# Feed-forward one segment behind the attention instead of two, and new orders for the first four steps and the last

## The chip, the cores and the metric

One Trainium2 chip, all 8 of its cores; each core takes one batch element and runs the same program on its own. The metric is the device time of the slowest core in microseconds.

## The reference

Each batch element x has 4096 rows of 1024 values; the attention works on 16 segments of 256 rows and carries a memory from one to the next.

```python
xn = layernorm(x)
# attention, per segment, 8 heads of 64
q, k, v = xn @ Wq, xn @ Wk, xn @ Wv
sq = elu(q) + 1
att_mem = sq @ mem / (sq @ z)
mem, z = mem + sk.T @ v, z + sum(sk)          # sk = elu(k) + 1
att = sigmoid(betas) * att_mem + (1 - sigmoid(betas)) * softmax(q @ k.T / 8) @ v
# feed-forward
real = xn @ cos(theta + theta_noise)          # 1024 x 1024
imag = xn @ sin(phi + phi_noise)              # 1024 x 1024
y = x + att @ Wo + sqrt(real**2 + imag**2)
```

## The kernel before

Each core loops over 16 segments of 256 rows, and each loop step mixes work of several segments on TensorE: attention of segment i, the q, k and v projections of segment i + 1, the layernorm of segment i + 2, and the feed-forward and output projection of segment i - 2. The order inside a step is a string of short names: `q`, `k`, `v` are projections, `s` scores, `p` transposed scores of the first three segments, `a` the read of the memory, `av` attention times v, `w` output projection, `c` and `e` the cosine products of the first and second 128 rows, `d` and `g` the sine products, `mg` the square root by logarithm and exponential, `fin` the last addition and the store. A mark behind a name takes it from a segment earlier (`-`) or later (`'`). The names F0 to F3 compute the cosine and sine weights on ScalarE, two passes each (F0 and F1 cosine, F2 and F3 sine), from theta, phi and their noise, 16 MB that arrive by DMA while the first steps run; no feed-forward product can begin before its weights stand. Steps -1 to 3 have orders of their own, steps 4 to 14 share `full`, step 15 is `last`, and since the feed-forward lags by two segments a step `final` does that of segment 15 alone. The engines wait for each other by semaphores, each in the order of its own queue.

Of the kernel before, what the change touches and what calls it, by code (L numbers as in the profile page):

```python
# [8 lines left out]
BF16 = mybir.dt.bfloat16  # L9
AF = mybir.ActivationFunctionType  # L10
# [6 lines left out]
NKT = D // 128  # L17
LAG = 2
TURN = 4
TP = 3  # L20
NXT = LAG + 3
NAT = LAG + 2
# [50 lines left out]
def build_nc():  # L73
# [57 lines left out]
    ffv = stg[1][:, :].bitcast(BF16)  # L131
    rr = [sbt(f"rr{u}", [128, 1024], BF16)[:, :] for u in range(2)]
    ii = [ffv[:, 2048 + 1024 * u:3072 + 1024 * u] for u in range(2)]
# [4 lines left out]
    omg = sbt("omg", [128, 512], BF16)  # L138
    m_sb = sbt("m_sb", [128, 256], BF16)
    nm = sbt("nm", [128, 16], F32)  # L140
# [24 lines left out]
    d_k = [slot("d_k0"), slot("d_k1")]  # L165
    d_m = slot("d_m")
    d_c = [slot(f"d_c{i}") for i in range(4)]
# [13 lines left out]
    def dunit():  # L181
        k = dn[0] % 2
        dn[0] += 1
        return k
# [34 lines left out]
    load_x(0)  # L219
    for n in range(3):  # L220
        load_w(n)
    T["betas"] = sp.dma(lambda e: e.dma_start(lns[:, 0:512], bet_d[0:1, :].broadcast_to([128, 512])), d_c[1])
    load_w(3)
    load_x(1)
# [20 lines left out]
    def gates():  # L245
        act.after(T["betas"])
        a = act.put(lambda e: e.activation(lns[:, 0:512], lns[:, 0:512], AF.Exp, scale=-1.0), sig=True)
        dve.after(a)
        b = dve.put(lambda e: e.tensor_scalar_add(lns[:, 0:512], lns[:, 0:512], 1.0), sig=True)
        dve.after(b)  # L250
        c = dve.put(lambda e: e.reciprocal(lns[:, 512:1024], lns[:, 0:512]), sig=True)
        dve.after(c, T["pool0"])
        dve.put(lambda e: e.tensor_scalar(omg[:, :], lns[:, 512:1024], -1.0, 1.0, ALU.mult, ALU.add))
        g4 = lns[:, 512:1024].rearrange("p (j r c) -> p j r c", r=2, c=64)
        gt3 = gt[:, :].rearrange("p (j c) -> p j c", c=65)
        dve.put(lambda e: e.tensor_copy(gt3[0:64, :, 0:64], g4[0:64, :, 0, :]))
        T["g"] = dve.put(lambda e: e.tensor_copy(gt3[64:128, :, 0:64], g4[64:128, :, 1, :]), sig=True)
        pe.after(T["zin"], T["pool0"])
        z = pe.put(lambda e: e.matmul(MEM[:, :], ones_r[:, :], zinit[:, :], start=True, stop=False,
                                      skip_group_check=True), sig=True)  # L260
        dve.after(z, T["g"])
        T["mz", 0] = dve.put(lambda e: e.tensor_tensor(mz[:, :], MEM[:, :], gt[:, :], ALU.mult), sig=True)
# [249 lines left out]
    def shift_rows(a):  # L512
        pe.after(T["mhl", a], m1free[0])
        for u in range(2):
            t = pe.put(lambda e, u=u: e.transpose(M1[0:80, 128 * u:128 * u + 128], mhl[:, 80 * u:80 * u + 80],
                                                  ident[:, :]), sig=(u == 1))
        T["mT", a] = t
        rows = qA[64:80, :].rearrange("p (h c) -> p h c", h=8)
        if a <= LAG:
            act.after(t, T.get(("ST", a - 1)))  # L520
            T["m", a] = m1free[0] = act.put(lambda e: e.activation(
                rows, M1[64:80, 0:256].unsqueeze(1).broadcast_to([16, 8, 256]), AF.Identity), sig=True)
            return
        dve.after(t, T.get(("m", a - 1)))
        T["msb", a] = m1free[0] = dve.put(lambda e: e.tensor_copy(m_sb[64:80, :], M1[64:80, 0:256]), sig=True)
        sp.after(T["msb", a], T.get(("ST", a - 1)))
        T["m", a] = sp.dma(lambda e: e.dma_start(rows, m_sb[64:80, :].unsqueeze(1).broadcast_to([16, 8, 256])), d_m)

# [118 lines left out]
    def ff_mm(f, u, w, n):  # L647
        half, kh = n // 2, n % 2
        w_b, dst, nm_ = ((cos_b, rr[u], "rr"), (sin_b, ii[u], "ii"))[w]
        if n == 0:  # L650
# [9 lines left out]
        if n == 3:  # L660
            T["ffd", f] = t
            act.after(t, T.get(("ss", f - 1, u)), T["fw", 7] if w else None)
            T[nm_, f, u] = dfree[k] = act.put(lambda e: e.activation(dst, Dp[k][:, :], AF.Square), sig=True)  # L663

    def magnitude(f, u):
        xs = xr_sb[f % 2][:, 1024 * u:1024 * u + 1024]
        dve.after(T["rr", f, u], T["ii", f, u], T.get(("ln_last",)))
        T["ss", f, u] = dve.put(lambda e: e.tensor_tensor(ss[:, :], rr[u], ii[u], ALU.add), sig=True)  # L668
        act.after(T["ss", f, u], T["pool0"], T.get(("fin_last",)))
        T["ln", f, u] = act.put(lambda e: e.activation(lns[:, :], ss[:, :], AF.Ln, bias=cb[:, 2:3]), sig=True)  # L670
        T["ln_last",] = T["ln", f, u]
        act.after(T["ln", f, u])
        T["mg", f, u] = act.put(lambda e: e.activation(lns[:, :], lns[:, :], AF.Exp, scale=0.5), sig=True)  # L673
# [14 lines left out]
    def fstream(part):  # L688
# [7 lines left out]
        else:  # L696
# [7 lines left out]
           "elk": ("b", k_elu), "cp": ("b", copies), "n": ("b", sk_natural), "vg": ("b", v_gate),  # L704
           "n-": ("a", sk_natural), "vg-": ("a", v_gate), "lnsc": ("c", ln_scale), "lnsh": ("c", ln_shift), "ldx": ("c2", load_x), "ldr": ("f1", load_xr),
           "ldr0": ("f", load_xr)}
    for n in range(4):
# [7 lines left out]
        ops[f"v{n}-"] = ("a", v_mm, n)  # L715
        for tag, shift in (("f0", "-"), ("f", ""), ("f1", "'")):
            ops[f"w{n}" + shift] = (tag, wo_mm, n)
# [4 lines left out]
    for u in range(2):  # L722
# [8 lines left out]
        ops[f"t{u}-"] = ("b", transp, u)  # L731
        for tag, shift in (("f0", "-"), ("f", ""), ("f1", "'")):
            ops[f"mg{u}" + shift] = (tag, magnitude, u)
            ops[f"fin{u}" + shift] = (tag, finish, u)

    def step(i, order):
        seg = {"a0": i - 1, "a": i, "b": i + 1, "c": i + 2, "c2": i + 4,
               "f0": i - LAG - 1, "f": i - LAG, "f1": i - LAG + 1}
        for name in order.split():
            if name[0] == "F":  # L740
                for m in range(2 * int(name[1]), 2 * int(name[1]) + 2):
                    fsine(m)
                continue
            if name[0] == "L":
# [5 lines left out]
            tag, fn, *args = ops[name]  # L750
            if 0 <= seg[tag] < NSEG and not (name == "ldr" and i < LAG):
                fn(seg[tag], *args)

    full = """d0 mg1- d1 x1- d2 s0 d3 k0 st0 k1 k2 k3 st1 s1 lnsc q0 fin1- elk z1 q1 q2 q3 a0 lnsh c0 c1 a1 af0 t0 c2 c3
        s2 af1 w0 z0 mg0 mu w1 v0 v1 n elq v2 v3 t1 s3 w2 vg w3 z2 g0 z3 g1 av0 g2 g3 e0 x0 fin0 e1 ldr
        ldx e2 e3 av1"""
    enter = "q0 q1 q2 q3 st0 st1 lnsc k0 k1 k2 k3 lnsh af0 af1 cp ldx"
    first = """s0 t0- t1- elk- q0 n- q1 W4a s1 elq- st0 q2 q3 W5d L0 s2 st1 k0 k1 s3 sh lnsc k2 k3 a0 sr v0- v1- a1
        v2- v3- mu vg- p0 lnsh af0 v0 elq p1 af1 v1 elk p2 t0 v2 p3 v3 cp ldx av0 t1 n av1 F0 L1 vg x0"""
    second = """s0 q0 x1- q1 s1 st0 q2 q3 s2 st1 k0 k1 s3 sh lnsc k2 k3 a0 sr v0 a1 v1 mu lnsh af0 p0 elq v2 p1 af1  # L760
        elk v3 p2 t0 p3 cp ldx t1 av0 n av1 F1 vg x0"""
    third = """s0 q0 x1- q1 q2 s1 st0 q3 k0 k1 s2 k2 k3 F2 c0 s3 sh c1 c2 c3 sr ldr0 a0 v0 v1 a1 st1 v2 mu
        lnsc elq v3 e0 elk e1 p0 e2 lnsh af0 e3 p1 af1 w0 w1 t0 p2 w2 w3 t1 p3 cp ldx ldr av0 av1 n F3 vg x0"""
    fourth = """q0 s0 q1 q2 st0 x1- st1 q3 d0- d1- d2- lnsc s1 lnsh d3- k0 k1 k2 z0 a0 k3 g0- z1 mg0- a1 mu g1- g2- g3- s2
        c0 fin0- mg1- c1 c2 af0 c3 z2 v0 av0 v1 v2 fin1- v3 elq t0 w2 s3 w3 d0 elk d1 d2 d3 g0 af1 z3 ldx
        x0 n g1 g2 ldr g3 vg w0 mg0 w1 t1 fin0 e0 e1 av1 e2 e3"""
    last = """c0 s0 c1 c2 c3 z0 d0 mg1- a0 d1 s1 x1- d2 z1 d3 w0 fin1- s2 w1 g0 g1 s3 g2 g3 mg0 z2 z3 e0 e1 e2 av0 ldr
        e3 w2 a1 fin0 w3 mg1 c0' c1' c2' c3' av1 d0' d1' d2' x1 d3' fin1 w0' mg0' w1' g0' g1' g2' g3'
        fin0' e0' e1' x0 e2' e3' w2' w3'"""
    final = "mg1- ldr0 c0 c1 c2 c3 fin1- d0 d1 d2 d3 w0 w1 w2 w3 mg0 e0 e1 e2 e3 fin0 g0 g1 g2 g3 mg1 fin1"  # L770

    for u in range(2):
        ln_stats(0, u)
        ln_scale(0, (u,))
        ln_shift(0, (u,))
        ln_affine(0, u)
        transp(0, u)
    wcast(0, act)
    wcast(1, dve)
    gates()  # L780
    wcast(2, act)
    wcast(3, act)
    load_x(2)
# [7 lines left out]
    step(NSEG - 1, last)  # L791
    step(NSEG + LAG - 1, final)

# [50 lines left out]
```

How the kernel before makes its waits and increments, by code:

```python
    def run(self, eng):  # L59
        for is_wait, a, b in self.items:
            if is_wait:
                eng.wait_ge(a, b)
            else:
                li = a(eng)
                if b is not None:
                    li.then_inc(b[0], b[1])
```

## Time and profile before

| | before |
|---|---|
| time, median of 3 runs | 594.26 us (594.20 to 594.52) |
| time of the profiled execution | 596.22 us |
| its span, slowest core (cores: 589.8 to 594.2) | 594.2 us |
| TensorE busy | 535.5 us, 90% |
| VectorE busy | 374.7 us, 63% |
| ScalarE busy | 354.5 us, 60% |
| share of TensorE in the chain that ended last | 83% |

The span is that of the slowest core by the profiler; the device time is a little above it. The busy shares are averages over stages with different limits. TensorE's wait that is longest in total is for the first layernorm, 14.9 us in two waits, the longest of 10.6 us.

### The profile page before, as it was taken

To read this page: it belongs to the slowest core of one execution; us is meant where nothing else is said; L and a number is where in the kernel's file an instruction comes from. 1 tells how busy PE (TensorE), PEld (TensorE's weight loads), DVE (VectorE), ACT (ScalarE), POOL (GpSimd) and SP (SyncE) were. 2 spreads that over 40 slices of the span, in tenths; PEclk is the share of its full clock that TensorE was granted. 3 is DMA by queue.
4 is the path that set the end of the run, shared out by engine and by line. 5 is a ranking of instruction groups with operands and counts; after the bars stand their busy time and mean duration, and the time that the engine had idled before them with its cause. 6 is when DMAs were issued, how large, how long until landed. Compare 5 with 4: busy or idle time off the path is not lost.

```text
span 594.2 us, 10933 instructions; the slowest of 8 cores (589.8 to 594.2 us)
## 1 busy us (share of the span) xinstructions
PE 535.5 (90%) x3947; PEld 297.0 (50%) x4007; DVE 374.7 (63%) x606; ACT 354.5 (60%) x492; POOL 20.2 (3%) x31
## 2 busy tenths in 40 slices
PE   0578696997999999999999999999999999999994
PEld 0455454644546464555546464646464645544441
DVE  3546484656567767576757676776867674655632
ACT  1425476697856567475747475757565674647534
POOL 1012230100000000000000000000000000000000
PEclk9968988898999999999999999999999999999998
DMA  7999999973275667766677667677677575545341
GB/s 192 286 334 269 283 272 228 251 183 135 72 174 146 132 205 143 213 124 216 115 187 151 162 175 146 200 132 222 109 215 131 135 142 142 108 138 129 133 150 71
DMA packets 131237, 103.30 MB, mean 174 GB/s; under 512 B 108001, under 2 KB 111074, under 8 KB 131186
## 3 DMA queue, kind: packets, MB, share of 16 engines
q1 hardware_dynamic: 126306, 84.79, 56.4%
q0 software_dynamic: 4880, 17.83, 12.3%
q8 instruction: 32, 0.52, 0.4%
q14 instruction: 19, 0.16, 0.1%
HBM read 59.08 MB, written 16.78 MB: 128 GB/s over the span
## 4 chain that ended last, share of the span: by engine, by line
PE 83%; ACT 5%; DVE 4%; issue 3%; DMA 3%; SPq 1%; DVEq 0%; ACTq 0%
PE pd L656 35%; PE pd L362 19%; PE pd L636 9%; PE pd L451 9%; PE pm L477 4%; DMA cos_b<-wk 3%; PE pm L591 3%; ACT PT L578 1%; PE pm L540 1%; DVE nm L484 1%; PE pm L572 1%; PE pmem L558 1%; DVE t L599 1%; DVE st L312 1%; ACT Pn L492 0%
## 5 line engine op out<-in xcount | busy, mean ns | idle before, releaser
L656 PE MATMUL pd<-sin_b,xnT 128*128 128x512 bf16 x486 | 116.5, 379 | 1.5 <-ACT lns L670 0.2
L656 PE MATMUL pd<-cos_b,xnT 128*128 128x512 bf16 x495 | 115.6, 379 | 2.1 <-issue 1.8
L484 DVE TENSOR_REDUCE nm<-pm 128x4 f32<-128x1024 f32 x64 | 78.3, 1223 | 60.3 <-PE pm L477 60.2
L492 ACT ACTIVATE Pn<-pm,nm 128x256 bf16<-128x256 f32 x208 | 81.3, 477 | 24.4 <-DVE nm L484 24.1
L656 PEld LDWEIGHTS pd<-cos_b,xnT 128*128 128x128 bf16 x512 | 47.7, 98 | 55.4 <-issue 0.9
L656 PEld LDWEIGHTS pd<-sin_b,xnT 128*128 128x128 bf16 x512 | 47.1, 98 | 53.6 <-issue 3.0
L362 PE MATMUL pd<-xnT,wq_b 128*128 128x256 bf16 x512 | 68.2, 295 | 2.7 <-DVE wq_b L216 1.8
L362 PE MATMUL pd<-xnT,wk_b 128*128 128x256 bf16 x512 | 63.6, 285 | 3.3 <-ACT wk_b L214 3.3
L663 ACT ACTIVATE rr<-pd 128x1024 bf16<-128x1024 f32 x32 | 32.7, 1020 | 54.8 <-PE pd L656 54.8
L636 PE MATMUL pd<-wo_b,aT 128*128 128x512 bf16 x243 | 62.1, 380 | 0.8 <-ACT v L457 0.2
L362 PEld LDWEIGHTS pd<-xnT,wq_b 128*128 128x128 bf16 x512 | 52.3, 106 | 16.3 <-issue 7.4
L451 PE MATMUL pd<-wv_b,xnT 128*128 128x512 bf16 x252 | 60.0, 385 | 0.3 <-issue 0.2
L362 PEld LDWEIGHTS pd<-xnT,wk_b 128*128 128x128 bf16 x512 | 51.6, 102 | 15.3 <-issue 5.1
L663 ACT ACTIVATE stg<-pd 128x1024 bf16<-128x1024 f32 x32 | 33.0, 1030 | 40.8 <-PE pd L656 40.8
L670 ACT ACTIVATE lns<-ss,cb 128x1024 f32<-128x1024 bf16 x32 | 36.9, 1154 | 31.7 <-DVE ss L668 31.7
L645 DVE TENSOR_TENSOR xr_sb<-pd,xr_sb 128x1024 f32<-128x1024 f32 x32 | 39.1, 1221 | 14.7 <-PE pd L636 14.7
L678 DVE TENSOR_TENSOR xr_sb<-xr_sb,lns 128x1024 f32<-128x1024 f32 x32 | 38.6, 1205 | 9.5 <-ACT lns L673 9.5
L312 DVE BATCH_NORM_STATS2 st<-x_sb 128x6 f32<-128x512 f32 x64 | 39.9, 679 | 6.8 <-DMA x_sb<-x 6.8
L597 DVE RECIPROCAL rd<-pm 128x8 f32<-128x8 f32 x32 | 6.6, 208 | 56.2 <-PE pm L591 56.2
L451 PEld LDWEIGHTS pd<-wv_b,xnT 128*128 128x128 bf16 x256 | 24.7, 99 | 28.0 <-issue 1.1
L673 ACT ACTIVATE lns<-lns 128x1024 f32<-128x1024 f32 x32 | 33.8, 1057 | 2.9
L636 PEld LDWEIGHTS pd<-wo_b,aT 128*128 128x128 bf16 x256 | 22.1, 98 | 26.9 <-issue 5.1
(96 smaller groups left out, 502.7 us busy)
## 6 DMA issues: line engine op xcount, KB each, us to landing
x_sb<-x SPq DMA_DIRECT2D x32, 512.0 KB, 9.0
xr_sb<-x SPq DMA_DIRECT2D x16, 1024.0 KB, 6.8
y<-xr_sb SPq DMA_DIRECT2D x32, 512.0 KB, 3.0
xr_sb<-wq SPq DMA_DIRECT2D x2, 1024.0 KB, 12.1
cos_b<-wk SPq DMA_DIRECT2D x2, 1024.0 KB, 17.6
sin_b<-wv SPq DMA_DIRECT2D x2, 1024.0 KB, 18.5
stg<-th POOLq DMA_DIRECT2D x2, 1024.0 KB, 11.7
stg<-thn POOLq DMA_DIRECT2D x2, 1024.0 KB, 14.0
```

Source lines behind the costliest of these rows:

```text
L312: lambda e, o=o, k=k: e.bn_stats(st6[:, 12 * u + 6 * k:12 * u + 6 * k + 6], xs[:, o:o + 512]),
L362: t = pe.put(lambda e, kt=kt: e.matmul(Dp[k][:, 256 * mt:256 * mt + 256], w_b[:, 512 * kt + 128 * mt:512 * kt + 128 * mt + 128], xt[:, 256 ...
L451: t = pe.put(lambda e, kt=kt: e.matmul(Dp[k][:, 512 * u:512 * u + 512], xt[:, 256 * kt + 128 * u:256 * kt + 128 * u + 128], wv_b[:, 512 * ...
L484: T["nm", a] = m0free[0] = dve.put(lambda e: e.reduce_max(nm[:, o:o + 4], M0[:, :].rearrange("p (g c) -> p g c", c=256), axis=AX.X, negate ...
L492: t = act.put(lambda e, h=h, g=2 * bank + sl: e.activation(Pn[u][:, 256 * h:256 * h + 256], M0[:, 256 * g:256 * g + 256], AF.Exp, bias=nm[ ...
L636: t = pe.put(lambda e, ft=ft: e.matmul(Dp[k][:, 512 * half:512 * half + 512], aT[f % NAT][:, 256 * ft + 128 * u:256 * ft + 128 * u + 128], ...
L645: T["r1", f, u] = dfree[k] = dve.put(lambda e: e.tensor_tensor(xs, Dp[k][:, :], xs, ALU.add), sig=True)
L656: t = pe.put(lambda e, kt=kt: e.matmul(Dp[k][:, 512 * half:512 * half + 512], xt[:, 256 * kt + 128 * u:256 * kt + 128 * u + 128], w_b[:, 1 ...
L663: T[nm_, f, u] = dfree[k] = act.put(lambda e: e.activation(dst, Dp[k][:, :], AF.Square), sig=True)
L670: T["ln", f, u] = act.put(lambda e: e.activation(lns[:, :], ss[:, :], AF.Ln, bias=cb[:, 2:3]), sig=True)
L673: T["mg", f, u] = act.put(lambda e: e.activation(lns[:, :], lns[:, :], AF.Exp, scale=0.5), sig=True)
L678: T["fin", f, u] = dve.put(lambda e: e.tensor_tensor(xs, xs, lns[:, :], ALU.add), sig=True)
```

## The change

The feed-forward lags by one segment instead of two: in step i it is that of segment i - 1, and the step `final` is gone, its segment being taken into `last`. The first four orders are written anew: cosine products of the first segment stand in the second step, those of the second in the third, and the sine products of the first three segments in the fourth; the output projections move with them. The buffer of the squared cosine product (`rr`) is doubled, one for even and one for odd segments. The entrance takes betas as one row instead of a copy in each of 128 partitions, computes the sigmoid on that row, splits it into three bf16 parts, and spreads it over the partitions by three matmuls with a row of ones. Names `Z` in the orders are matmuls on nothing that is used (`keep_busy`, twice the number of matmuls that is named). The shift rows of segments past the third, a branch that no order reached, go out. The order `full` is the same, written on one line.

```diff
-LAG = 2
+LAG = 1
 TURN = 4
 TP = 3
-NXT = LAG + 3
+NXT = 5
...
-    rr = [sbt(f"rr{u}", [128, 1024], BF16)[:, :] for u in range(2)]
+    rr = [[sbt(f"rr{i}{u}", [128, 1024], BF16)[:, :] for u in range(2)] for i in range(2)]
...
-    for n in range(3):
+    T["betas"] = sp.dma(lambda e: e.dma_start(lns[0:1, 0:512], bet_d[0:1, :]), d_c[1])
+    for n in range(4):
         load_w(n)
-    T["betas"] = sp.dma(lambda e: e.dma_start(lns[:, 0:512], bet_d[0:1, :].broadcast_to([128, 512])), d_c[1])
-    load_w(3)
     load_x(1)
...
     def gates():
-        act.after(T["betas"])
-        a = act.put(lambda e: e.activation(lns[:, 0:512], lns[:, 0:512], AF.Exp, scale=-1.0), sig=True)
+        row, parts = lns[0:1, 512:1024], rr[0][0][0:1, :]
+        hi, mid, low = parts[:, 0:512], parts[:, 512:1024], rr[0][1][0:1, 0:512]
+        act.after(T["betas"], T["pool0"])
+        a = act.put(lambda e: e.activation(row, lns[0:1, 0:512], AF.Exp, scale=-1.0), sig=True)
+        act.after(a)
+        a = act.put(lambda e: e.activation(row, row, AF.Ln, bias=gt[0:1, 0:1]), sig=True)
+        act.after(a)
+        a = act.put(lambda e: e.activation(row, row, AF.Exp, scale=-1.0), sig=True)
         dve.after(a)
-        b = dve.put(lambda e: e.tensor_scalar_add(lns[:, 0:512], lns[:, 0:512], 1.0), sig=True)
-        dve.after(b)
-        c = dve.put(lambda e: e.reciprocal(lns[:, 512:1024], lns[:, 0:512]), sig=True)
-        dve.after(c, T["pool0"])
-        dve.put(lambda e: e.tensor_scalar(omg[:, :], lns[:, 512:1024], -1.0, 1.0, ALU.mult, ALU.add))
-        g4 = lns[:, 512:1024].rearrange("p (j r c) -> p j r c", r=2, c=64)
+        a = dve.put(lambda e: e.tensor_copy(hi, row), sig=True)
+        dve.after(a)
+        a = dve.put(lambda e: e.tensor_tensor(row, row, hi, ALU.subtract), sig=True)
+        dve.after(a)
+        a = dve.put(lambda e: e.tensor_copy(mid, row), sig=True)
+        dve.after(a)
+        a = T["gparts"] = dve.put(lambda e: e.tensor_tensor(low, row, mid, ALU.subtract), sig=True)
+
+    def gate_spread():
+        hi, mid, low = rr[0][0][0:1, 0:512], rr[0][0][0:1, 512:1024], rr[0][1][0:1, 0:512]
+        pe.after(T["gparts"], T["pool0"], m0free[0])
+        for n, part in enumerate((hi, mid, low)):
+            t = pe.put(lambda e, part=part, n=n: e.matmul(M0[:, 0:512], ones_r[:, :], part,
+                                                          start=(n == 0), stop=(n == 2)), sig=(n == 2))
+        T["gspread"] = t
+        dve.after(t)
+        dve.put(lambda e: e.tensor_scalar(omg[:, :], M0[:, 0:512], -1.0, 1.0, ALU.mult, ALU.add))
+        g4 = M0[:, 0:512].rearrange("p (j r c) -> p j r c", r=2, c=64)
         gt3 = gt[:, :].rearrange("p (j c) -> p j c", c=65)
         dve.put(lambda e: e.tensor_copy(gt3[0:64, :, 0:64], g4[0:64, :, 0, :]))
-        T["g"] = dve.put(lambda e: e.tensor_copy(gt3[64:128, :, 0:64], g4[64:128, :, 1, :]), sig=True)
+        T["g"] = m0free[0] = dve.put(lambda e: e.tensor_copy(gt3[64:128, :, 0:64], g4[64:128, :, 1, :]), sig=True)
...
-        if a <= LAG:
-            act.after(t, T.get(("ST", a - 1)))
-            T["m", a] = m1free[0] = act.put(lambda e: e.activation(
-                rows, M1[64:80, 0:256].unsqueeze(1).broadcast_to([16, 8, 256]), AF.Identity), sig=True)
-            return
-        dve.after(t, T.get(("m", a - 1)))
-        T["msb", a] = m1free[0] = dve.put(lambda e: e.tensor_copy(m_sb[64:80, :], M1[64:80, 0:256]), sig=True)
-        sp.after(T["msb", a], T.get(("ST", a - 1)))
-        T["m", a] = sp.dma(lambda e: e.dma_start(rows, m_sb[64:80, :].unsqueeze(1).broadcast_to([16, 8, 256])), d_m)
+        act.after(t, T.get(("ST", a - 1)))
+        T["m", a] = m1free[0] = act.put(lambda e: e.activation(
+            rows, M1[64:80, 0:256].unsqueeze(1).broadcast_to([16, 8, 256]), AF.Identity), sig=True)
...
-        w_b, dst, nm_ = ((cos_b, rr[u], "rr"), (sin_b, ii[u], "ii"))[w]
+        w_b, dst, nm_ = ((cos_b, rr[f % 2][u], "rr"), (sin_b, ii[u], "ii"))[w]
...
-            act.after(t, T.get(("ss", f - 1, u)), T["fw", 7] if w else None)
+            act.after(t, T.get(("ss", f - 1 if w else f - 2, u)), T["fw", 7] if w else None)
...
+    def keep_busy(n):
+        k = dunit()
+        pe.after(T["ident"], T["pool0"], dfree[k])
+        for i in range(2 * n):
+            t = pe.put(lambda e: e.matmul(Dp[k][:, 0:512], ident[:, :], v1[:, 0:512], start=True, stop=True),
+                       sig=(i == 2 * n - 1))
+        dfree[k] = t
...
-    full = """d0 mg1- d1 x1- d2 s0 d3 k0 st0 k1 k2 k3 st1 s1 lnsc q0 fin1- elk z1 q1 q2 q3 a0 lnsh c0 c1 a1 af0 t0 c2 c3
-        s2 af1 w0 z0 mg0 mu w1 v0 v1 n elq v2 v3 t1 s3 w2 vg w3 z2 g0 z3 g1 av0 g2 g3 e0 x0 fin0 e1 ldr
-        ldx e2 e3 av1"""
-    enter = "q0 q1 q2 q3 st0 st1 lnsc k0 k1 k2 k3 lnsh af0 af1 cp ldx"
-    first = """s0 t0- t1- elk- q0 n- q1 W4a s1 elq- st0 q2 q3 W5d L0 s2 st1 k0 k1 s3 sh lnsc k2 k3 a0 sr v0- v1- a1
-        v2- v3- mu vg- p0 lnsh af0 v0 elq p1 af1 v1 elk p2 t0 v2 p3 v3 cp ldx av0 t1 n av1 F0 L1 vg x0"""
-    second = """s0 q0 x1- q1 s1 st0 q2 q3 s2 st1 k0 k1 s3 sh lnsc k2 k3 a0 sr v0 a1 v1 mu lnsh af0 p0 elq v2 p1 af1
-        elk v3 p2 t0 p3 cp ldx t1 av0 n av1 F1 vg x0"""
-    third = """s0 q0 x1- q1 q2 s1 st0 q3 k0 k1 s2 k2 k3 F2 c0 s3 sh c1 c2 c3 sr ldr0 a0 v0 v1 a1 st1 v2 mu
-        lnsc elq v3 e0 elk e1 p0 e2 lnsh af0 e3 p1 af1 w0 w1 t0 p2 w2 w3 t1 p3 cp ldx ldr av0 av1 n F3 vg x0"""
-    fourth = """q0 s0 q1 q2 st0 x1- st1 q3 d0- d1- d2- lnsc s1 lnsh d3- k0 k1 k2 z0 a0 k3 g0- z1 mg0- a1 mu g1- g2- g3- s2
-        c0 fin0- mg1- c1 c2 af0 c3 z2 v0 av0 v1 v2 fin1- v3 elq t0 w2 s3 w3 d0 elk d1 d2 d3 g0 af1 z3 ldx
-        x0 n g1 g2 ldr g3 vg w0 mg0 w1 t1 fin0 e0 e1 av1 e2 e3"""
-    last = """c0 s0 c1 c2 c3 z0 d0 mg1- a0 d1 s1 x1- d2 z1 d3 w0 fin1- s2 w1 g0 g1 s3 g2 g3 mg0 z2 z3 e0 e1 e2 av0 ldr
-        e3 w2 a1 fin0 w3 mg1 c0' c1' c2' c3' av1 d0' d1' d2' x1 d3' fin1 w0' mg0' w1' g0' g1' g2' g3'
-        fin0' e0' e1' x0 e2' e3' w2' w3'"""
-    final = "mg1- ldr0 c0 c1 c2 c3 fin1- d0 d1 d2 d3 w0 w1 w2 w3 mg0 e0 e1 e2 e3 fin0 g0 g1 g2 g3 mg1 fin1"
-
+    full = """d0 mg1- d1 x1- d2 s0 d3 k0 st0 k1 k2 k3 st1 s1 lnsc q0 fin1- elk z1 q1 q2 q3 a0 lnsh c0 c1 a1 af0 t0 c2 c3 s2 af1 w0 z0 mg0 mu w1 v0 v1 n elq v2 v3 t1 s3 w2 vg w3 z2 g0 z3 g1 av0 g2 g3 e0 x0 fin0 e1 ldr ldx e2 e3 av1"""
+    enter = "Z2 W0a W1a G0 q0 q1 q2 q3 Z4 W2a W3d G1 Z3 k0 k1 st0 st1 k2 k3 lnsc lnsh af0 af1 cp ldx"
+    first = """t0- elk- Z3 s0 t1- Z2 st0 elq- k0 k1 s1 k2 n- k3 W4a st1 s2 W5d q0 q1 lnsc s3 q2 q3 a0 v0- v1- sh lnsh af0
+        sr a1 v2- af1 v3- elk v0 p0 v1 elq p1 t0 v2 p2 mu t1 p3 L0 cp vg- n av0 v3 av1 x0 vg F0 L1 ldx"""
+    second = """s0 q0 q1 q2 q3 st0 s1 k0 a0 k1 s2 k2 st1 k3 lnsc s3 v0 lnsh sh a1 mu af0 sr v1 p0 F1 p1 v2 elk t0 x1- elq v3
+        p2 af1 e0 n p3 e1 t1 av0 e2 e3 c0 cp ldx av1 c1 c2 vg x0 c3"""
+    third = """s0 c0 s1 c1 F2 c2 s2 st0 c3 s3 q0 q1 sh st1 q2 q3 a0 k0 k1 R0 a1 sr k2 k3 lnsc v0 mu v1 R1 v2 p0 v3 lnsh af0
+        x1- elk e0 af1 elq e1 p1 e2 p2 t0 e3 w0- w1- w2- w3- p3 ldx av0 n av1 vg F3 cp t1 x0"""
+    fourth = """w0- w1- s0 w2- w3- k0 k1 k2 k3 st0 d0= s1 elk d1= d2= z0 st1 d3= q0 q1 a0 q2 z1 lnsc q3 lnsh a1 g0= mg0= g1=
+        g2= af0 g3= s2 d0- d1- fin0= d2- d3- mg1= mu af1 av0 g0- g1- fin1= g2- ldx g3- mg0- s3 x1- R2 fin0-
+        z2 d0 d1 d2 d3 v0 v1 v2 v3 c0 mg1- c1 c2 z3 c3 w0 fin1- w1 vg t0 x0 w2 w3 n mg0 t1 e0 e1 e2 elq e3
+        g0 g1 av1 g2 ldr g3 fin0"""
+    last = """s0 e0 e1 e2 z0 mg1- s1 e3 c0 c1 c2 s2 x1- c3 d0 d1 z1 d2 s3 d3 e0' e1' z2 e2' fin1- e3' a0 w0 mg0 w1 w2 w3
+        z3 g0 av0 g1 g2 a1 x0 fin0 g3 d0' mg1 av1 ldr d1' x1 fin1 d2' d3' c0' c1' c2' c3' mg0' w0' w1' g0'
+        g1' fin0' g2' g3' mg1' w2' w3' fin1'"""
+
+    keep_busy(10)
     for u in range(2):
         ln_stats(0, u)
         ln_scale(0, (u,))
+    for u in range(2):
         ln_shift(0, (u,))
         ln_affine(0, u)
+    for u in range(2):
         transp(0, u)
-    wcast(0, act)
-    wcast(1, dve)
-    gates()
-    wcast(2, act)
-    wcast(3, act)
     load_x(2)
...
-    step(NSEG + LAG - 1, final)
```

## Rows read from the trace of the kernel before

**Rows 1.** Busy time by stretch: stretch, length, engines busy (x instructions), clock, DMA share, GB/s.
```profile
30.00:40.00 10.00, 7.07 (x46) 4.77 (x44) 5.30 (x11) 2.77 (x5) 1.60 (x2) 0.67 1.03 323
...
100.00:120.00 20.00, 17.31 (x153) 11.82 (x154) 11.00 (x19) 13.99 (x12) 2.41 (x2) 0.83 1.07 256
120.00:140.00 20.00, 15.03 (x134) 7.85 (x128) 12.13 (x24) 14.31 (x14) 0.00 (x0) 1.00 0.76 224
...
200.00:240.00 40.00, 39.63 (x291) 21.13 (x295) 28.34 (x46) 24.43 (x39) 0.00 (x0) 1.00 0.67 161
```

**Rows 2.** Timeline of ScalarE, the end: start, duration, engine, line, operation, idle before.
```profile
575.23 1.02 ACT L663 ACTIVATE stg<-pd 128x1024 bf16<-128x1024 f32 x1 [1.77 <-PE pd L656]
...
585.59 1.02 ACT L663 ACTIVATE stg<-pd 128x1024 bf16<-128x1024 f32 x1 [1.77 <-PE pd L656]
```

**Rows 3.** Timeline of ScalarE, 100 to 145 us.
```profile
104.11 3.89 ACT L300 ACTIVATE cos_b<-sin_b,cb 128x2048 bf16<-128x2048 f32 x2
...
141.43 3.71 ACT L300 ACTIVATE sin_b<-stg 128x2048 bf16<-128x2048 f32 x2
```

More of the change, by code:

```diff
@@ L138, in build_nc @@
     omg = sbt("omg", [128, 512], BF16)
-    m_sb = sbt("m_sb", [128, 256], BF16)
     nm = sbt("nm", [128, 16], F32)
@@ L165, in build_nc @@
     d_k = [slot("d_k0"), slot("d_k1")]
-    d_m = slot("d_m")
     d_c = [slot(f"d_c{i}") for i in range(4)]
@@ L667, in magnitude @@
         dve.after(T["rr", f, u], T["ii", f, u], T.get(("ln_last",)))
-        T["ss", f, u] = dve.put(lambda e: e.tensor_tensor(ss[:, :], rr[u], ii[u], ALU.add), sig=True)
+        T["ss", f, u] = dve.put(lambda e: e.tensor_tensor(ss[:, :], rr[f % 2][u], ii[u], ALU.add), sig=True)
         act.after(T["ss", f, u], T["pool0"], T.get(("fin_last",)))
@@ L704, in build_nc @@
            "elk": ("b", k_elu), "cp": ("b", copies), "n": ("b", sk_natural), "vg": ("b", v_gate),
-           "n-": ("a", sk_natural), "vg-": ("a", v_gate), "lnsc": ("c", ln_scale), "lnsh": ("c", ln_shift), "ldx": ("c2", load_x), "ldr": ("f1", load_xr),
-           "ldr0": ("f", load_xr)}
+           "n-": ("a", sk_natural), "vg-": ("a", v_gate), "lnsc": ("c", ln_scale), "lnsh": ("c", ln_shift), "ldx": ("c2", load_x), "ldr": ("f1", load_xr)}
     for n in range(4):
@@ L715, in build_nc @@
         ops[f"v{n}-"] = ("a", v_mm, n)
-        for tag, shift in (("f0", "-"), ("f", ""), ("f1", "'")):
+        for tag, shift in (("f00", "="), ("f0", "-"), ("f", ""), ("f1", "'")):
             ops[f"w{n}" + shift] = (tag, wo_mm, n)
@@ L731, in build_nc @@
         ops[f"t{u}-"] = ("b", transp, u)
-        for tag, shift in (("f0", "-"), ("f", ""), ("f1", "'")):
+        for tag, shift in (("f00", "="), ("f0", "-"), ("f", ""), ("f1", "'")):
             ops[f"mg{u}" + shift] = (tag, magnitude, u)
             ops[f"fin{u}" + shift] = (tag, finish, u)
+    def keep_busy(n):
[5 more added lines that the diff above has]
+        dfree[k] = t
     def step(i, order):
         seg = {"a0": i - 1, "a": i, "b": i + 1, "c": i + 2, "c2": i + 4,
-               "f0": i - LAG - 1, "f": i - LAG, "f1": i - LAG + 1}
+               "f00": i - LAG - 2, "f0": i - LAG - 1, "f": i - LAG, "f1": i - LAG + 1}
         for name in order.split():
@@ L742, in step @@
                     fsine(m)
+                continue
+            if name[0] == "Z":
+                keep_busy(int(name[1:]))
+                continue
+            if name[0] == "G":
+                (gates, gate_spread)[int(name[1])]()
+                continue
+            if name[0] == "R":
+                load_xr(int(name[1]))
                 continue
@@ L750, in step @@
             tag, fn, *args = ops[name]
-            if 0 <= seg[tag] < NSEG and not (name == "ldr" and i < LAG):
+            if 0 <= seg[tag] < NSEG:
                 fn(seg[tag], *args)
-    full = """d0 mg1- d1 x1- d2 s0 d3 k0 st0 k1 k2 k3 st1 s1 lnsc q0 fin1- elk z1 q1 q2 q3 a0 lnsh c0 c1 a1 af0 t0 c2 c3
-        s2 af1 w0 z0 mg0 mu w1 v0 v1 n elq v2 v3 t1 s3 w2 vg w3 z2 g0 z3 g1 av0 g2 g3 e0 x0 fin0 e1 ldr
-        ldx e2 e3 av1"""
-    enter = "q0 q1 q2 q3 st0 st1 lnsc k0 k1 k2 k3 lnsh af0 af1 cp ldx"
```

## The prediction

> From 160 us on the kernel is bound by TensorE: in 200 to 240 us it is busy 39.63 of 40 us at full clock [rows 1]. The repeated step keeps its order, so its price should not change. What can move lies before about 145 us and at the end.
>
> Price first: between the Square passes of the last segment's sine product for the first rows (start 575.23) and its sine product for the second rows (585.59) TensorE runs 48 matmuls of 512 columns, 0.216 us each [rows 2]. The separate final step holds 80 of them, 17.3 us, all in the tail; the change removes it. The work goes to the entrance. The sine weights are complete only at about 145 us (last Sin pass at 141.43) but the cosine weights at 108 [rows 3], so the cosine products of the second segment, 32 matmuls or 6.9 us, can run in the third step, where TensorE is idle 2.7 us in 100 to 120 and 5.0 us in 120 to 140 [rows 1]. The other 48 land in the fourth step, which is full: 10.4 us come back. Net gain 6.9 us. At the end two quarters of an output projection (8 matmuls, 1.7 us) now run under the last magnitude chain: 1.7 us more.
>
> The rest is the entrance: TensorE is granted 0.67 of its clock in 30 to 40 us and 0.83 in 100 to 120 [rows 1]. The DMA share falls to 0.76 in 120 to 140, so the loads are done before the last Sin pass runs; with less waiting on engines it could run 5 us sooner. Sum: 594.3 - 6.9 - 1.7 - 5 = about 581 us.
>
> The strongest way to be slower: the DMA engines are full until 120 us [rows 1], so Sin passes put earlier in the orders could hold ScalarE, and with it every exponential behind them, until the weights land; ten microseconds lost so in the second and third steps give 596 us.
>
> I predict 581 us, range 573 to 588; chances 0.91 faster by over 0.2%, 0.03 within 0.2%, 0.06 slower by over 0.2%.

## The result and the profile after

| | before | after |
|---|---|---|
| time, median | 594.23 us (593.78 to 594.52, 4 runs) | 586.19 us (585.63 to 586.71, 4 runs) |
| ratio, 95% interval | | 0.9859 (0.9845 to 0.9872) |
| time of the profiled execution | 596.22 us | 585.63 us |
| its span, slowest core | 594.2 us | 583.7 us |
| TensorE busy | 535.5 us, 90% | 540.2 us, 93% |
| VectorE busy | 374.7 us, 63% | 373.3 us, 64% |
| ScalarE busy | 354.5 us, 60% | 355.7 us, 61% |

The kernel is 8.0 us faster. The two profiled executions lie 10.6 us apart, more than the medians, so stretches are read from all cores below, and totals from the timed runs. Runs in which a die was disturbed are left out of every median and ratio.

Busy time by stretch of the changed kernel, the same stretches and columns as [rows 1]:

```profile
30.00:40.00 10.00, 5.94 (x42) 3.41 (x41) 4.87 (x10) 2.32 (x4) 1.41 (x2) 0.83 1.01 344
100.00:120.00 20.00, 18.87 (x170) 11.27 (x171) 13.10 (x24) 10.76 (x10) 2.41 (x2) 1.00 1.06 263
120.00:140.00 20.00, 17.20 (x141) 10.24 (x142) 9.82 (x19) 13.53 (x15) 0.00 (x0) 0.94 0.93 209
200.00:240.00 40.00, 39.47 (x309) 21.24 (x313) 28.71 (x49) 25.23 (x42) 0.00 (x0) 1.00 0.64 159
```

The clock of 100 to 120 is 1.00 instead of 0.83, and the middle is as full as it was. The core of [rows 1] was the latest of its eight, some 4 us behind their median when segment 1 begins, so its stretches are shifted. On the median of the eight cores TensorE is busy 19.5 us before and 19.0 after in 100 to 120, and 14.9 and 17.5 us in 120 to 140.

ScalarE's timeline of the changed kernel: the pair of Sin passes that completes the cosine weights, the pair that completes the sine weights, and the Square of the last sine product. They answer to [rows 3] and [rows 2].

```profile
88.24 3.90 ACT L315 ACTIVATE cos_b<-sin_b,cb 128x2048 bf16<-128x2048 f32 x2
...
139.64 3.71 ACT L315 ACTIVATE sin_b<-stg 128x2048 bf16<-128x2048 f32 x2
...
575.13 1.02 ACT L672 ACTIVATE stg<-pd 128x1024 bf16<-128x1024 f32 x1 [0.97 <-PE pd L665]
```

Between these two cores the cosine weights are complete 15.9 us sooner and the sine weights 1.8 us sooner, but here too the core of before was the latest. On the median of the eight cores the last cosine pair starts 11.8 us sooner (99.6 to 87.8), and the last sine pair 0.9 us later (137.8 to 138.7). From the last Square to the end of the span it is 8.6 us in both kernels (583.7 - 575.13; 594.2 - 585.59).

The start of the first row-maximum reduction of each segment marks the beginning of a step on every core. On core 7 of the changed kernel the second step, for one, lasts from the first of these lines to the second, 39.2 us:

```profile
68.97 1.22 DVE L499 TENSOR_REDUCE nm<-pm 128x4 f32<-128x1024 f32 x1
...
108.16 1.22 DVE L499 TENSOR_REDUCE nm<-pm 128x4 f32<-128x1024 f32 x1 [0.60 <-PE pm L492]
```

From these starts, the median of the eight cores, in us (the last three columns belong to experiments; the last holds the products of both segments in step 2):

| stretch | before | after | new entrance alone | lag move alone | products in step 2 |
|---|---|---|---|---|---|
| to the scores of segment 1 (steps -1 and 0) | 72.5 | 67.4 | 67.2 | 72.5 | 67.0 |
| step 1 ("second") | 29.5 | 38.9 | 31.0 | 38.6 | 37.5 |
| step 2 ("third") | 37.7 | 34.6 | 35.0 | 34.6 | 40.5 |
| step 3 ("fourth") | 41.1 | 49.2 | 41.1 | 49.2 | 52.9 |
| steps 4 to 14 | 345.9 | 345.9 | 346.0 | 346.0 | 345.9 |
| step 15 to the end | 64.1 | 45.0 | 64.1 | 45.0 | 45.0 |

Five stretches move: -5.1, +9.4, -3.1, +8.1 and -19.0 us. The repeated step does not. The marks do not cut quite where the orders do: in the changed kernel some 14 matmuls of output projection (3 us) that belong to the fourth order run ahead of its first scores and are counted to step 2.

In step 2 the granted clock differs. Its first 6 us on core 7, in the columns of [rows 1], before and after:

```profile
101.75:107.75 6.00, 6.00 (x42) 4.42 (x41) 2.77 (x4) 1.83 (x2) 0.23 (x1) 0.69 1.08 334
```

```profile
108.16:114.16 6.00, 4.98 (x31) 1.86 (x30) 4.42 (x5) 5.97 (x5) 2.29 (x2) 1.00 1.11 251
```

On the median of the cores the clock of these 6 us is 0.71 before, with TensorE never idle, and 1.00 after; over the whole step it is 0.86 and 1.00.

### The profile page after: what moved, and what is told of

Read it like the earlier page. It is cut to its first block, busy times and chain, and to the rows that moved or that the text cites. A ratio compares the mean times of both kernels' runs of the same rounds, so it can differ in the third digit from the quotient of the medians.

```text
span 583.7 us, 11013 instructions; the slowest of 8 cores (579.3 to 583.7 us)
## 1 busy us (share of the span) xinstructions
PE 540.2 (93%) x3993; PEld 296.6 (51%) x4058; DVE 373.3 (64%) x608; ACT 355.7 (61%) x494; POOL 20.5 (4%) x31
## 4 chain that ended last, share of the span: by engine, by line
PE 84%; DMA 6%; ACT 4%; issue 2%; DVE 2%; SPq 1%; DVEq 0%; ACTq 0%
PE pd L665 37%; PE pd L377 19%; PE pd L645 10%; PE pd L466 8%; DMA Pn<-kT 4%; PE pm L492 3%; PE pm L600 3%; DMA xr_sb<-wq 2%; PE pm L549 1%; PE pm L581 1%; DVE nm L499 1%; ACT PT L587 1%; PE pmem L567 1%; PE pd L748 1%; ACT cos_b L315 1%
## 5 line engine op out<-in xcount | busy, mean ns | idle before, releaser
L665 PE MATMUL pd<-cos_b,xnT 128*128 128x512 bf16 x496 | 117.6, 383 | 2.0 <-issue 1.8
L672 ACT ACTIVATE rr<-pd 128x1024 bf16<-128x1024 f32 x32 | 32.8, 1024 | 59.4 <-PE pd L665 59.4
L377 PE MATMUL pd<-xnT,wq_b 128*128 128x256 bf16 x512 | 60.7, 278 | 2.1 <-ACT wq_b L212 2.1
L377 PE MATMUL pd<-xnT,wk_b 128*128 128x256 bf16 x512 | 59.4, 273 | 1.1 <-DVE xnT L369 0.8
L377 PEld LDWEIGHTS pd<-xnT,wq_b 128*128 128x128 bf16 x512 | 49.5, 99 | 12.8 <-issue 6.2
L377 PEld LDWEIGHTS pd<-xnT,wk_b 128*128 128x128 bf16 x512 | 49.5, 98 | 10.9 <-issue 2.6
L687 DVE TENSOR_TENSOR xr_sb<-xr_sb,lns 128x1024 f32<-128x1024 f32 x32 | 38.6, 1205 | 9.7 <-ACT lns L682 9.6
```

The lines of the kernel that those rows point to most:

```text
L377: t = pe.put(lambda e, kt=kt: e.matmul(Dp[k][:, 256 * mt:256 * mt + 256], w_b[:, 512 * kt + 128 * mt:512 * kt + 128 * mt + 128], xt[:, 256 ...
L665: t = pe.put(lambda e, kt=kt: e.matmul(Dp[k][:, 512 * half:512 * half + 512], xt[:, 256 * kt + 128 * u:256 * kt + 128 * u + 128], w_b[:, 1 ...
L687: T["fin", f, u] = dve.put(lambda e: e.tensor_tensor(xs, xs, lns[:, :], ALU.add), sig=True)
```

## The experiments

Two theories were put up. A: the move of the feed-forward is what shortens the kernel, and the lead of the new entrance is eaten in the second step. B: the entrance carries the gain and the move pays only for itself. Two runs undo one half each.

### The new entrance alone

```diff
-LAG = 1
+LAG = 2
-    rr = [[sbt(f"rr{i}{u}", [128, 1024], BF16)[:, :] for u in range(2)] for i in range(2)]
+    rr = 2 * [[sbt(f"rr{u}", [128, 1024], BF16)[:, :] for u in range(2)]]
...
     second, third, fourth, last, final: those of the kernel before
     (enter, first, gates, gate_spread, keep_busy: those of the changed kernel)
```

> The kernel before (feed-forward two behind, old orders of steps 1, 2, 3 and 15, separate final step) with the new entrance alone: betas as a row, filler matmuls, new orders of steps -1 and 0. In the profiles the new entrance reaches the scores of segment 1 about 6 us sooner (68.0 against 76.9 us on the profiled cores, 64.6 to 70.2 against 71.5 to 76.9 over all cores). Theory A, the lag move is what shortens the kernel and a lead of the entrance is eaten by the second step (copies of q and k that queue behind the weight loads, and the slow clock after that wait): 591 to 594.5 us. Rival B, the lead passes through and is what the kernel gained, the moved feed-forward paying for itself only: 585 to 588.5 us.

588.64 us, ratio 0.9914 (0.9887 to 0.9941): 5.5 us faster than before, just above B's range and well below A's. What TensorE waited for between 60 and 140 us, on the slowest core (engine, its line, what ended the wait: us in total, times, longest):

```profile
PE pm L581 <- DMA Pn<-kT: 5.3, 1, 5.3
PE pm L600 <- ACT PT L587: 2.8, 3, 1.3
```

The wait that A named is there, on all eight cores (5.3 to 6.1 us), but by the table the second step is only 1.5 us longer. The lead of 5.3 us is not eaten.

The last pair of Sin passes, core 7 of the kernel before, of this run and of the changed kernel:

```profile
137.81 3.71 ACT L300 ACTIVATE sin_b<-stg 128x2048 bf16<-128x2048 f32 x2
...
132.02 3.71 ACT L315 ACTIVATE sin_b<-stg 128x2048 bf16<-128x2048 f32 x2
...
140.02 3.71 ACT L315 ACTIVATE sin_b<-stg 128x2048 bf16<-128x2048 f32 x2
```

On the median of the eight cores it starts at 137.8, 131.6 and 138.7 us: the new entrance alone brings it forward by 6.2 us, and the rest of the change puts it back.

### The lag move alone

```diff
-    T["betas"] = sp.dma(lambda e: e.dma_start(lns[0:1, 0:512], bet_d[0:1, :]), d_c[1])
+    T["betas"] = sp.dma(lambda e: e.dma_start(lns[:, 0:512], bet_d[0:1, :].broadcast_to([128, 512])), d_c[1])
...
     gates, enter, first and the start: those of the kernel before, no keep_busy
     (LAG = 1, second, third, fourth, last: those of the changed kernel)
```

> The changed kernel with the old entrance put back: betas copied to 128 partitions, no filler matmuls, old orders of steps -1 and 0. Theory A (the lag move carries the gain, the entrance's lead is lost in the second step anyway): 585 to 588.5 us. Rival B (the entrance carries the gain): 591 to 595 us. Between the two, the parts add up and neither stands for the whole.

590.92 us, ratio 0.9945 (0.9929 to 0.9961): 3.3 us faster than before, just under B's range and far above A's. Neither theory holds: the parts add up. The product of the two ratios, 0.9914 x 0.9945, is 0.9859, the ratio of the whole change; by their intervals it is known to about 0.3%, some 2 us. Stretch by stretch they do not add up exactly: step 2 is 2.7 us shorter with the entrance alone, 3.1 with the lag move alone, and 3.1 with both. The last Sin pair starts at 143.5 us here (median of the cores), 5.7 later than before.

### Filler in the wait of the second step

```diff
-    second = """... a1 mu af0 sr v1 p0 F1 p1 ...
+    second = """... a1 mu af0 sr v1 Z9 p0 F1 p1 ...
```

> The changed kernel with 18 filler matmuls of 512 columns in the second step ahead of the first transposed scores, where TensorE waits 3.9 us for a DMA copy of k at 80.9 us and then runs at a granted clock of 0.50 from 85 to 100 us. Theory A, the slow clock after the wait costs time: TensorE is busy 11.8 us in 85 to 100, half of it would go, less what waits for ScalarE there: 581 to 584 us. Rival B, what bounds the stretch is ScalarE (Sin passes and table loads, 86.9 to 93.5) or a later wait for the sine weights: within 1 us of 586.2.

585.84 us, ratio 0.9859 (0.9845 to 0.9874): B, no difference. Busy time by stretch, core 4 of both; first the changed kernel, then with the filler:

```profile
80.00:85.00 5.00, 1.11 (x7) 0.37 (x5) 2.64 (x5) 1.87 (x1) 1.55 (x3) 0.81 1.07 279
85.00:90.00 5.00, 3.73 (x16) 1.88 (x15) 0.00 (x0) 4.07 (x3) 1.86 (x3) 0.50 1.06 274
90.00:95.00 5.00, 3.10 (x17) 1.52 (x16) 2.87 (x5) 4.97 (x5) 0.00 (x0) 0.50 1.06 214
95.00:100.00 5.00, 5.00 (x22) 2.76 (x21) 0.00 (x0) 3.13 (x4) 0.00 (x0) 0.50 1.05 179
```

```profile
80.00:85.00 5.00, 4.75 (x24) 2.10 (x23) 2.42 (x5) 1.79 (x1) 0.10 (x1) 1.00 1.07 324
85.00:90.00 5.00, 2.79 (x26) 1.75 (x24) 0.72 (x2) 4.51 (x4) 3.31 (x4) 1.00 1.04 266
90.00:95.00 5.00, 1.55 (x8) 0.56 (x6) 2.15 (x4) 4.92 (x4) 0.00 (x0) 0.67 1.06 217
95.00:100.00 5.00, 4.93 (x29) 2.97 (x30) 0.00 (x0) 2.96 (x3) 0.00 (x0) 0.64 1.06 162
```

The filler did what it was for up to 90 us: the clock stays at 1.00. TensorE only does its work sooner and then waits for ScalarE, and behind that wait the clock is low again (0.67 and 0.64). So the run shows that the slow clock of 85 to 90 us cost nothing; what that of 95 to 100 us costs, where TensorE is busy throughout, it does not show. TensorE's waits for ScalarE's exponentials, 60 to 110 us, core 4, in the changed kernel and with the filler:

```profile
PE pm L581 <- ACT PT L587: 2.3, 3, 1.3
```

```profile
PE pm L581 <- ACT PT L587: 5.0, 3, 3.4
```

### Copies of q and k by the engines

```diff
+        if b == 1:
+            T["qA", b] = engine_copies(dve, qT[b % 2], qA, T["qT", b], T.get(("ST", b - 1)))
+            T["kA", b] = engine_copies(act, kT[b % 2], kA, T["kT", b], T.get(("ST", b - 1)))
+            return
```

Here `engine_copies` copies the two halves of 64 partitions by `tensor_copy` or by `activation` with Identity.

> The changed kernel with the copies of q and k of segment 1 made by VectorE and ScalarE instead of four DMAs that take up to 20.9 us to land. Theory A, this wait of 3.9 us and the slow clock that follows it are where the entrance's lead goes: 578 to 583 us. Rival B, the lead is lost later all the same (Sin passes, third step): 585 to 587 us.

583.26 us, ratio 0.9815 (0.9793 to 0.9838), some 2.6 us under the changed kernel (0.9815 against 0.9859 of 594.2), just above A's range: its direction, but less than it expected. The wait for the DMA, 3.3 to 5.1 us on the eight cores of the changed kernel, is gone, the second step takes 36.5 us instead of 38.9, and the lead gained there stays to the end. In the changed kernel the copies of segment 1 take this long from issue to landing (tile of the copies, 60 to 90 us):

```profile
DMA to landing us min/median/max: 10.6/15.8/20.9
```

The Trainium skill, page "Trainium Kernel Development and Optimization", section "Key Constraints", says that DMAs issued from different engines' queues run on the same 16 DMA engines and interleave. The trace agrees: the copies, of 128 KB each, are issued by SyncE and the weights by GpSimd, and a copy takes up to 20.9 us to land while the DMA share stands at 1.05 to 1.07.

### Both pairs of cosine products in the third step

```diff
-        p2 af1 e0 n p3 e1 t1 av0 e2 e3 c0 cp ldx av1 c1 c2 vg x0 c3"""
+        p2 af1 n p3 t1 av0 cp ldx av1 vg x0"""
-    third = """s0 c0 s1 c1 F2 c2 s2 st0 c3 s3 q0 ...
-        x1- elk e0 af1 elq e1 p1 e2 p2 t0 e3 w0- w1- w2- w3- p3 ldx av0 n av1 vg F3 cp t1 x0"""
+    third = """s0 e0- s1 e1- F2 e2- s2 st0 e3- s3 q0 ...
+        x1- elk c0- af1 elq c1- p1 c2- p2 t0 c3- e0 e1 e2 e3 w0- w1- w2- w3- p3 c0 ldx av0 c1 n av1 c2 vg F3 c3 cp t1 x0"""
```

> The changed kernel with the 32 cosine products of the first segment moved from the second step to the third, which then holds 64; everything else as changed. On the changed kernel the second step takes about 38.6 us and the third 34.6 (medians of the cores, from scores to scores); in the kernel before 29.5 and 37.7. Theory A, the products cost their work of 6.9 us in whichever step they stand, since TensorE's idle times there are short waits inside the chain of a step: the second step shrinks to about 31, the third grows to about 41, and the kernel takes 584.5 to 588 us. Rival B, the third step has the idle time that was counted on and the second was the wrong place: the third stays under 38 and the kernel takes 580 to 584 us.

Median 593.1 us, ratio 0.9982 (0.9963 to 1.0001): nearly all of the gain is lost, and neither theory said so. The third step grows by 5.9 us, as A had it, but the second shrinks by only 1.4, and the fourth grows by 3.7; the last Sin pair starts 3.2 us later than in the changed kernel (141.9 against 138.7, medians). In the second step of the changed kernel, then, the 32 products cost 1.4 us, and in the third, in this order, 5.9 and more.

A part of the 5.9 us is likely the clock and not the place. Without the products TensorE is idle 12.7 us in the second step instead of 9.4, and the third begins at a low clock, on core 7 as follows (0.69 on the median of the cores, against 1.00 in the changed kernel):

```profile
105.27:111.27 6.00, 5.76 (x23) 1.74 (x21) 2.96 (x4) 0.00 (x0) 1.22 (x1) 0.63 1.03 314
```

That is worth some 1.9 us (an estimate: 6 us times 0.31). In the whole third step TensorE's idle time falls only from 3.5 to 2.5 us by the 32 products more. Why the second step is long without them is seen on ScalarE; its timeline in this run, core 7:

```profile
85.75 1.02 ACT L587 ACTIVATE PT<-pm 128x1024 bf16<-128x1024 f32 x1 [4.34 <-PE pm L581]
86.79 1.28 ACT L315 ACT_TABLE_LOAD   x1
88.08 3.89 ACT L315 ACTIVATE cos_b<-sin_b,cb 128x2048 bf16<-128x2048 f32 x2
92.00 1.28 ACT L587 ACT_TABLE_LOAD   x1
93.29 1.02 ACT L587 ACTIVATE PT<-pm 128x1024 bf16<-128x1024 f32 x1
```

The Sin passes of the cosine weights, with a table load ahead and one behind, stand between the first and the second exponential: 6.5 us. With the entrance alone, where they come after all four, the same core has

```profile
92.55 1.02 ACT L587 ACTIVATE PT<-pm 128x1024 bf16<-128x1024 f32 x1 [0.84 <-PE pm L581]
94.91 1.02 ACT L449 ACTIVATE skn<-pm 128x1024 bf16<-128x1024 bf16 x1 [1.34 <-PE pm L444]
95.95 1.28 ACT L315 ACT_TABLE_LOAD   x1
97.25 3.90 ACT L315 ACTIVATE cos_b<-sin_b,cb 128x2048 bf16<-128x2048 f32 x2
```

and the step takes 31.0 us instead of 37.5. On the medians of the cores the three parts of the second step are, in us:

| part | entrance alone | changed kernel | products in step 2 |
|---|---|---|---|
| start to the first exponential | 17.7 | 17.8 | 18.0 |
| first to second exponential | 2.6 | 7.5 | 7.5 |
| second exponential to the end | 10.7 | 13.9 | 12.0 |

So 5.0 of the 7.9 us by which the changed kernel's step is longer lie between these two exponentials, where ScalarE has no idle time. It is 7.5 us with the filler and with the engines' copies too, so neither the clock nor the copies make it. The two orders differ in more than the place of these passes, and moving the passes back was not run by itself.

### No filler in the entrance

```diff
-    enter = "Z2 W0a W1a G0 q0 q1 q2 q3 Z4 W2a W3d G1 Z3 k0 ...
-    first = """t0- elk- Z3 s0 t1- Z2 st0 ...
+    enter = "W0a W1a G0 q0 q1 q2 q3 W2a W3d G1 k0 ...
+    first = """t0- elk- s0 t1- st0 ...
-    keep_busy(10)
```

> The changed kernel without the filler matmuls of the entrance (20 ahead of everything, and 2 x 2, 4, 3 in step -1 and 2 x 3, 2 in step 0). With the new entrance the scores of segment 1 begin at about 67 us, with the old at 72.5. Theory A, the fillers hold the granted clock up, and that is the entrance's lead: segment 1 begins at 71 to 73 us and the kernel takes 589 to 592 us. Rival B, the lead comes from the row of betas and the new orders: segment 1 begins at 66 to 68.5 us and the kernel takes 585 to 587.5 us.

588.27 us, ratio 0.9897 (0.9866 to 0.9928), between the two theories: about 2.3 us of the gain (0.9859 against 0.9897 of 594.2), though the intervals overlap a little. Segment 1 begins at 70.9 us, against 67.4 with the fillers and 72.5 before. Busy time by stretch, core 7; first the changed kernel, then without the fillers:

```profile
30.00:40.00 10.00, 6.16 (x48) 3.78 (x45) 5.93 (x12) 2.32 (x4) 1.60 (x2) 0.91 1.04 321
40.00:50.00 10.00, 9.99 (x89) 7.16 (x88) 9.20 (x14) 3.96 (x4) 1.22 (x1) 0.92 1.07 266
```

```profile
30.00:40.00 10.00, 5.75 (x39) 3.97 (x38) 2.82 (x6) 2.32 (x4) 1.60 (x2) 0.67 1.05 325
40.00:50.00 10.00, 8.15 (x62) 5.59 (x61) 7.64 (x11) 1.90 (x3) 1.22 (x1) 0.68 1.08 279
```

All cores agree: in 30 to 40 us the clock is 0.67 on each of the eight without the fillers and 0.83 to 0.97 with them, in 40 to 50 us 0.61 to 0.79 against 0.86 to 1.00. Here the clock does go with time.

## Why the forecast held in direction and fell short in size

The forecast was 581 us, 13.3 us under the measured 594.3 of before: 8.6 us from the move of the feed-forward and 5 from the new entrance. The kernel took 586.2, 8.0 less. The main cause of what was measured is two gains that add up, to within the 2 us or so that the intervals leave. The new entrance alone, with the feed-forward still two segments behind, took 588.6 us (5.5 less than before); the lag move alone, with the old entrance, took 590.9 us (3.3 less); the product of their ratios, 0.9914 and 0.9945, is that of the whole change, 0.9859. So the entrance brought what it was to bring, and the move 5 us less.

The lengths of steps below are medians of the eight cores, each from the first row maximum of one segment's scores to that of the next; the second, third and fourth step are those of segments 1, 2 and 3.

- **The price and the end: right.** The final step was priced by 80 matmuls of 512 columns at 0.216 us, 17.3 us, and 1.7 us more for the two quarters of output projection that now run under the last square root. From the last segment's scores to the end the cores took 64.1 us before and 45.0 after, 19.0 less. The repeated step was to keep its price: 345.9 us for eleven steps in both.
- **The 48 products in the fourth step: right.** 10.4 us were to come back there, as the step was full. It went from 41.1 to 49.2 us, 8.1 more, with TensorE idle 0.1 us in it before and none after. The rest stands ahead of the mark: some 14 matmuls of output projection (3 us) now run before the step's first scores, where 8 smaller ones of the projection (0.9 us) ran.
- **The 32 cosine products: this step of the forecast failed.** It put them at nothing, as work that the third step takes into TensorE's idle time, 2.7 and 5.0 us in two stretches of 20 us. That reading was of the latest core; on the median core the two idle times are 0.5 and 5.1 us. And the third step does not get them: it holds 32 cosine products in both kernels, the second segment's in place of the first's, and the 32 more stand in the second step. There the forecast had no cost, and the step grew from 29.5 to 38.9 us (38.6 with the lag move alone). The third gave 3.1 us back. With the old entrance the move costs 6.0 us over these two steps, with the new one 7.5.
- **What makes the second step long is mostly its order, not the products.** With the products taken out of it the step still took 37.5 us, so they cost 1.4; with the old order (the entrance alone changed) it took 31.0. Of the 7.9 us between 31.0 and 38.9, 5.0 lie between the first and the second exponential of the step, 7.5 us instead of 2.6: ScalarE there runs the Sin passes that complete the cosine weights, 6.5 us with their two table loads, without a pause. That the step would shrink by as much with these passes alone moved back was argued from the timelines, not run.
- **The idle time of the third step is poor room.** With the products of both segments put there the kernel took 593.1 us, almost the time of before: the third step grew by 5.9 us over the changed kernel, the fourth by 3.7, and TensorE's idle time in the third fell only from 3.5 to 2.5 us. Some 1.9 of the 5.9 us are an estimate for the lower clock with which the step then begins (0.69 instead of 1.00 in its first 6 us).
- **What the third step gave back goes with the clock.** Before, TensorE was never idle in its first 6 us, at a granted clock of 0.71; after, the clock is 1.00, and the step is 3.1 us shorter although about 2 us more of matmul work fall into it. The forecast named the slow clock of this time and set no price on it.
- **The entrance: right in size.** 5 us were to come from the last Sin pass running sooner. With the entrance alone it started 6.2 us sooner (137.8 to 131.6 us, medians of the cores) and the kernel was 5.5 us faster. In the whole change it started 0.9 us later than before (138.7), as the new orders of the next steps put it back, and the kernel was faster all the same; so the time does not hang on that pass alone. The lead is there already when the scores of segment 1 begin, at 67.4 us instead of 72.5. Without the filler matmuls they began at 70.9 and the kernel took 588.3 us, so more than half of the lead is the fillers', which go with a higher granted clock (in 30 to 40 us 0.83 to 0.97 over the cores, 0.67 without them).
- **The way to be slower came true in part.** Sin passes put earlier in ScalarE's order were to hold the exponentials behind them; they did, but by running, not by waiting for weights, and the end's 19.0 us paid for it.
- **One cost was not foreseen at all.** The faster entrance meets a copy of k that lands late, while the weights stream; TensorE waited 3.3 to 5.1 us for it on the eight cores, and on none with the old entrance and the same orders behind it. With this segment's copies made by VectorE and ScalarE the kernel took 583.3 us.

Put together by the marks of the cores: -5.1 + 9.4 - 3.1 + 8.1 - 19.0 = -9.7 us, more than the 8.0 of the timed runs; the profiled execution of before was a long one, 596.2 us against a median of 594.2.

## What to carry to other kernels

Work taken from a full stretch at its full price saves only what it doesn't cost where it lands, and a low busy share there is no promise: ask which wait the work would fill, and what its inputs (here weights from Sin passes) push back on another engine. The same 32 products cost 1.4 us in one step and 5.9 us or more in the next, in the two orders that were run. Read idle time from the median of the cores, not from the latest one. Two halves of a change are told apart cheaply by running each alone; where their ratios multiply to that of the whole within their intervals, neither hides much of the other.

## What the runs showed of the hardware

- A slow clock cost time where TensorE set the pace, and nothing to be seen where ScalarE did. In the second step 18 filler matmuls held the granted clock at 1.00 (2.4 GHz) in 85 to 90 us, which had run at 0.50 (1.2 GHz) after a wait of 3.9 us; TensorE then waited for ScalarE, the clock was 0.67 and 0.64 in the next two stretches of 5 us, and the kernel took 585.8 us against 586.2. The third step, which before began with TensorE never idle for 6 us at a clock of 0.71 and after at 1.00, became 3.1 us shorter with about 2 us more of matmul work in it. In the entrance, fillers with which the clock of 30 to 40 us rose from 0.67 to 0.83 and more were worth about 2.3 us.
- A switch between Exp and Sin costs one table load of 1.28 us in each direction, and the next pass starts 0.01 us after its end (in the timeline with the products of both segments in the third step: 86.79 + 1.28, next start 88.08). The Trainium skill, page "ScalarE: Activation LUTs", section "What ACT_TABLE_LOAD costs", gives 1283 ns for the load, with which the rows agree, and about 1380 ns of drain beside it, of which they show nothing: the load at 86.79 begins 0.02 us after the pass before it ended (85.75 + 1.02).
- Copies from partitions 64 to 127 into 0 to 63 and within 0 to 63, by VectorE (0.42 us for 64 x 1024) and ScalarE (1.05 us), took the place of DMAs that landed after 10.6 to 20.9 us while weights were streaming.
